# Four of the last pass's ten weight rows loaded during the second up projection, partial-sum staging moved to the fifth ring slot

**Profiler page.** One profiled execution on the slowest core, in us unless ns is written; L12 is line 12 of the kernel. 1 busy time (PEld: TensorE's weight loads), 2 busy tenths in 40 slices (PEclk: granted clock), 3 DMA queues, 4 the chain that ended last, 5 costly groups with the idle time before them and its releaser, 6 DMA issues.

```text
span 3418.0 us, 37844 instructions; the slowest of 8 cores (3400.3 to 3418.0 us)
## 1 busy us (share of the span) xinstructions
PE 3220.0 (94%) x16184; PEld 1557.6 (46%) x16184; DVE 661.0 (19%) x1049; ACT 483.0 (14%) x703; POOL 124.5 (4%) x239
## 2 busy tenths in 40 slices
PE   6889999999889999999999999999999999989974
PEld 2367446844444444444444444444444444434431
DVE  3378100043610011000000000000000000111387
ACT  2123100124630000000000000000100000000155
POOL 0000000000000000000000000000000000000000
PEclk9999999999999999999999999999999999999997
DMA  9583663514673334433435544455544445997674
GB/s 159 88 132 56 102 103 62 79 17 158 222 148 62 74 74 79 81 75 74 74 74 103 105 100 99 99 101 105 127 74 74 76 79 104 194 202 199 207 282 197
DMA packets 69718, 386.51 MB, mean 113 GB/s; under 512 B 8112, under 2 KB 8496, under 8 KB 34096
## 3 DMA queue, kind: packets, MB, share of 16 engines
q0 software_dynamic: 33840, 243.35, 41.4%
q1 hardware_dynamic: 35712, 140.73, 12.0%
HBM read 560.28 MB, written 67.11 MB: 184 GB/s over the span
## 4 chain that ended last, share of the span: by engine, by line
PE 81%; DMA 7%; DVE 4%; ACT 3%; issue 3%; DVEq 1%; SPq 0%; ACTq 0%; POOLq 0%
PE psp L564 36%; PE psp L640 23%; PE psp L386 9%; PE psp L395 6%; DMA pb_d<-stb 5%; PE psp L686 3%; PE psp L513 2%; PE psp L492 2%; DVE xc L705 1%; DVE xs L861 1%; ACT ob L1094 1%; DMA bet<-bet_d 1%; DVEq L725 1%; DVE pt L952 1%; DMA cs<-cst 1%
## 5 line engine op out<-in xcount | busy, mean ns | idle before, releaser
L564 PE MATMUL psp<-hid,wf 128*128 128x512 bf16 x5120 | 1110.9, 380 | 6.6 <-DMA wf<-Wf 5.5
L640 PE MATMUL psp<-wf,hb 128*128 128x512 bf16 x3456 | 757.4, 382 | 27.9 <-DVE stb L914 26.3
L564 PEld LDWEIGHTS psp<-hid,wf 128*128 128x128 bf16 x5120 | 501.8, 98 | 613.8 <-issue 13.6
L640 PEld LDWEIGHTS psp<-wf,hb 128*128 128x128 bf16 x3456 | 339.7, 98 | 444.3 <-issue 43.6
L905 DVE TENSOR_TENSOR hb<-rl 128x512 bf16<-128x512 bf16 x128 | 54.5, 426 | 1494.9 <-ACT rl L1121 1494.9
L386 PE MATMUL psp<-xc,w 128*128 128x512 bf16 x1024 | 231.9, 388 | 16.3 <-DVE xc L705 16.3
L640 PE MATMUL psp<-wf,moe 128*128 128x512 bf16 x1024 | 222.3, 379 | 1.6 <-DVE hb L905 1.6
L1121 ACT ACTIVATE rl<-psp 128x512 bf16<-128x512 f32 x128 | 76.4, 597 | 918.4 <-PE psp L564 918.4
L686 PE MATMUL psp<-wc,hb 128*128 128x512 bf16 x640 | 149.3, 398 | 27.0 <-DVE pt L925 27.0
L386 PEld LDWEIGHTS psp<-xc,w 128*128 128x128 bf16 x1024 | 100.4, 99 | 147.5 <-issue 33.4
L640 PEld LDWEIGHTS psp<-wf,moe 128*128 128x128 bf16 x1024 | 100.1, 98 | 122.7 <-issue 2.1
(11 more groups left out here) (142 smaller groups left out, 1499.7 us busy)
## 6 DMA issues: line engine op xcount, KB each, us to landing
wf<-Wup POOLq DMA_DIRECT2D x64, 1024.0 KB, 8.4
wf<-Wf POOLq DMA_DIRECT2D x32, 1024.0 KB, 8.8
wf<-WdA POOLq DMA_DIRECT2D x32, 1024.0 KB, 9.1
xc<-xb POOLq DMA_DIRECT2D x16, 1024.0 KB, 33.6
xs<-xn SPq DMA_DIRECT2D x8, 2048.0 KB, 9.7
y_d<-xs SPq DMA_DIRECT2D x8, 2048.0 KB, 7.7
pa_d<-sta SPq DMA_DIRECT2D x64, 256.0 KB, 8.2
stb<-pa_d SPq DMA_DIRECT2D x64, 256.0 KB, 5.9
```

Of the source, the lines that this page charges most:

```text
L564: mm = t.matmul(psp[:, f % 4], w[:, 128 * c:128 * c + 128], x[:, c] if nk == 32 else x[:, c, 512 * h:512 * h + 512], start=(c == 0), stop= ...
L640: mm = t.matmul(psp[:, tc], src[:, c, 128 * tc:128 * tc + 128], w[:, 512 * k:512 * k + 512], start=(is_start and k == 0), stop=(is_stop an ...
```

**Timings so far.**

| what | value |
|---|---|
| time, median of 3 runs | 3428.92 us (3421.43 to 3429.48) |
| the profiled execution's time | 3419.53 us |
| its span, slowest core (core 3) | 3418.0 us |
| spans of the other cores | 3400.3 to 3417.6 us |
| mean granted TensorE clock by core | 0.975 to 0.980 |
| TensorE (PE) busy in the span | 3220.0 us (94%) |
| VectorE (DVE), ScalarE (ACT) busy | 661.0 us, 483.0 us |
| bytes by GpSimd's DMA queue / the other queue | 243.35 MB / 140.73 MB |
| mean rate of the core's DMA | 113 GB/s |

**Reference program.**

```python
# hidden_states: [4, 2048, 4096]; up_w: [4096, 8192]; down_w: [8192, 4096]
h = relu(hidden_states @ up_w) ** 2
shared_out = h @ down_w
x_latent = hidden_states @ fc1_w                 # 4096 -> 2048
expert_out = x_latent @ expert_w                 # 2048 -> 2048
moe_out = expert_out * sum(routing_weights)      # top 2 of 8 gate logits
routed_out = moe_out @ fc2_w                     # 2048 -> 4096
y = layernorm(shared_out + routed_out) * gamma + beta
out = x + layernorm(y)
```

**Change tried.** Rows 6 to 9 of `wc` now lie where `moe` was (144 to 176 KB) and are loaded during the second up projection, one behind every sixth up tile; rows 0 to 5 lie at 0 to 48 KB, where `hid` was, and come one behind each third tile of output blocks 1 to 6. The eight `stb` buffers move to 64 to 80 KB, the place of ring slot 4 and `sta`; so in down B the ring has four slots, and the first reads of `pa_d` wait for the end of the up projection instead of the end of down A. `yb`, a buffer of the last pass, moves too.

```diff
 def ring_slot(n):
     ...
+    if n >= T_DB:
+        return (n - T_DB) % 4
     return (n - 2) % 5
+
+def prev_tile(n):
+    return max(m for m in range(n) if ring_slot(m) == ring_slot(n))
...
-    stb = [at(f"stb{s}", [128, 512], F32, (160 + 2 * s) * KB) for s in range(8)]
-    wc = [at(f"wc{k}", [128, H], BF16, (8 * k if k < 8 else 144 + 8 * (k - 8)) * KB) for k in range(10)]
+    stb = [at(f"stb{s}", [128, 512], F32, (64 + 2 * s) * KB) for s in range(8)]
+    wc = [at(f"wc{k}", [128, H], BF16, (8 * k if k < 6 else 144 + 8 * (k - 6)) * KB) for k in range(10)]
...
-    yb = at("yb", [128, H], F32, 160 * KB)
+    yb = at("yb", [128, H], F32, 48 * KB)
...
-                m = 0 if n == 7 else n - 5
+                m = prev_tile(n)
...
             g.dma_start(dst, src).then_inc(wf_ld[s], 16)
-            if n >= T_DB and (n - T_DB) % 3 == 2 and 1 <= (n - T_DB) // 3 <= 5:
-                fb = (n - T_DB) // 3
+            if n < T_DB and n >= T_UB and (n - T_UB) % 6 == 5 and n < T_UB + 24:
+                k = 6 + (n - T_UB) // 6
+                g.wait_ge(dn_mm, 64)
+                g.dma_start(wc[k][:], WdC[k]).then_inc(wc_ld, 16)
+            if n >= T_DB and (n - T_DB) % 3 == 2 and 1 <= (n - T_DB) // 3 <= 6:
+                k = (n - T_DB) // 3 - 1
                 g.wait_ge(f_mm, F_UB + 64)
-                g.wait_ge(dn_mm, 64)
-                for k in (2 * fb - 2, 2 * fb - 1):
-                    g.dma_start(wc[k][:], WdC[k]).then_inc(wc_ld, 16)
+                g.dma_start(wc[k][:], WdC[k]).then_inc(wc_ld, 16)
...
         for s in range(4):
             y.wait_ge(pa_st[s], 256)
-        y.wait_ge(dn_mm, 64)
+        y.wait_ge(f_mm, F_UB + 64)
         for tc in range(8):
             load_pa(0, tc)
```

**Outcome.** New time over old: 0.9927, so faster.

The kernel with the change takes 3408.17 us (median of 8 runs) against 3428.49 us for the kernel before (8 runs). The ratio of undisturbed runs is 0.9927, 95% interval 0.9899 to 0.9956, which on 3428.49 us is 25 us. (The medians contain a few executions in which one die ran at a lower clock; the ratio does not.)

The account below looks back on a forecast made before the run. It took full DMA in the second down projection, delaying partial-sum adds, to cost TensorE 38.7 us (26.3 us waits, the rest lowered clock). With 27 us expected back from 3428.49 us, it predicted 3402 us, range 3388 to 3422.

Parts of the forecast that it names:

- 27 us: Second down projection: time the change was expected to give back, out of 38.7 us lost.
- 38.7 us lost in down B: Second down projection: 1,408 matmuls take 340.4 us against 301.7 us at the undisturbed rate, so 38.7 us are lost.
- The mechanism that it named: Second down projection: full DMA delays partial-sum adds and TensorE waits; moving four of ten weight rows to the up projection relieves it.
- the partial sums' DMA time: Per output block of the second down projection: 4 MB of partial sums take about 10 us of DMA.
- The path through the partial sums: Second down projection: staging buffers' store and reload take 20 to 32 us in full DMA; adds idle 76.4 us until reloads land.
- The clock: Second down projection: beyond 26.3 us of TensorE waits, the rest of the 38.7 us goes with a clock of 0.91 to 0.94.
- The room left: Per output block of 37.7 us of matmuls: DMA demand falls from 36 to 30 us, which should fit, though not loosely.
- The costs: Second down projection: four ring slots leave about 38 us ahead against landings of 8.4 to 21.4 us; last pass unchanged.
- strongest way to no gain: Second down projection: contention survives, first partial-sum reads crowd its start, late stores stall, four slots add weight waits; ends near 3432 us.

**Why the prediction was right, and where its sizes were off.**

The forecast was 3402 us (range 3388 to 3422), faster, by giving back 27 us of an estimated 38.7 us lost in down B. The kernel came out at 0.9927 of the time before, 25 us less, which is 3403 us. The mechanism that it named is the one that the runs show; one term of its sum, the partial sums' DMA time, was too small, and that it came so near has some luck in it.

**The main cause, as measured.** Two weight rows per output block ask for more than the DMA delivers in that block's time, and TensorE pays through the partial sums: the add of a PSUM bank needs its A sum in the staging buffer, whose read needs the buffer's last store, and both stand in the crowd. The second down projection (down B) took, as the mean of eight cores:

| kernel | rows in down B | down B, us | TensorE's waits for the adds, us | GB/s moved, 2880 to 3120 us |
|---|---|---|---|---|
| before | 10, two per block | 336.6 | 24.7 | 197 |
| changed layout, loads as before | 10, two per block | 335.6 | 25.3 | 197 |
| before, the two rows of a block apart | 10, two per block | 335.2 | 23.7 | 194 |
| after | 6, one per block | 311.1 | 5.3 | 201 |
| layout of before, five slots | 8, one per block | 309.0 | 3.7 | 205 |
| changed, loads of rows left out | 0 | 303.7 | 0.0 | 182 |

Putting only the rows back into the changed kernel brought back 24.5 of the 25.5 us (311.1 to 335.6 us). With one row per block the kernel before, in its own layout, ran down B in 309.0 us although eight rows were loaded there and not six. So the change gains by thinning the rows to one per block, and its new layout is only a way to do so.

**Why two do not fit.** A block takes 303.7 / 8 = 38.0 us when nothing waits. It moves 4 MiB of partial sums and 2.75 MiB of ring tiles (the block's own weights), and one more for each row: with two rows 9.18 million bytes, which in 38.0 us is 242 GB/s; with one 214; with none 187. Measured were 194 to 197 GB/s with two rows (so the block stretches), 201 to 205 with one (a small loss, 5 to 7 us, is left) and 182 with none (no wait at all). These windows take in the edges of down B; from the last add of block 0 to that of block 5 alone the means of the eight cores were 198 to 202, 206 to 207 and 187 GB/s. Where the rate comes up against its bound, device memory or the DMA engines, no run here tells. The casting loads read twice what they write, so the traffic at device memory is higher, by an estimate about 303 GB/s in down B before (46.95 MB moved in 240 us on core 3, of which 25.74 MB are casts). The Trainium skill, "HBM Reference", section Specifications (TRN2), gives about 358 GB/s per core as the share when both cores of a domain are active; the estimate lies below it, which neither bears it out nor contradicts it.

**The path through the partial sums: right.** The forecast held that the adds were late, because a staging buffer's store and reload took too long in a crowded DMA. With no row loaded in down B the slowest store or read of a staging buffer landed in 13.6 us, against 34.5 us before, and no add waited for a read. The Trainium skill, "DMA: Bandwidth & Descriptors", section Queues, rings and completion order, says that each DMA engine takes turns between the queues that have work for it; that a load on GpSimd's queue delays stores on SyncE's queue agrees with it.

**The clock: right.** The forecast put TensorE's lost time down to 26.3 us of waits and to the lowered clock behind them. In the kernel before (core 3), an 8.4 us wait ended at 2950.6 us; us, busy of five engines, clock, DMA share, GB/s:

```profile
2940.00:2946.00 6.00, 2.21 (x11) 0.78 (x8) 0.00 (x0) 0.00 (x0) 0.00 (x0) 0.93 1.01 208
2946.00:2952.00 6.00, 1.42 (x4) 0.58 (x5) 1.45 (x3) 0.00 (x0) 0.00 (x0) 0.50 0.84 268
2952.00:2958.00 6.00, 6.00 (x22) 2.34 (x20) 0.55 (x1) 0.00 (x0) 0.00 (x0) 0.72 0.76 203
2958.00:2964.00 6.00, 6.00 (x30) 2.70 (x29) 0.00 (x0) 0.00 (x0) 1.58 (x3) 1.00 0.92 205
```

The clock falls to 0.50 (1.2 GHz) while TensorE is idle and is back at 1.00 only in the fourth stretch; the third holds 22 matmuls instead of 30. Of the 336.6 - 303.7 = 32.9 us lost on the mean core, 24.7 are waits and the other 8.2 this: on the six cores with a record of every matmul, matmuls came 8.8 us in all behind the undisturbed pace, practically all of it within 12 us of a wait's end, and with no row in down B nothing. A wait that goes away gives its clock back too.

**The loss was over-sized a little.** The forecast put it at 38.7 us, from 340.4 us on the slowest core against 301.7 us at the undisturbed matmul rate. The stage with no waits for adds takes 303.7 us, and the mean core took 336.6 us: 32.9 us. The change gave back 25.5 of them and left 7.4; the forecast of 27 came near because the over-sized loss went with an over-sized remainder, 11.7 us. No working led to the 27 itself; that it was so close is in part luck.

**The room left was mis-sized, because the partial sums were put too low.** The forecast added up DMA time per output block of 37.7 us: 15 us for the ring tiles, 5.5 for each row and about 10 for the partial sums, which makes 36 us with two rows and 30 with one. By this sum two rows would fit too, so it does not explain the loss. The traces tell the time by queue, 2880 to 3120 us (packets, MB, share of the 16 engines; q0 is GpSimd's queue, q1 the other), first in the kernel before (core 3), then with no row in down B (core 0):

```profile
q0 software_dynamic: 3705, 25.74, 63.4%
q1 hardware_dynamic: 11552, 21.04, 30.6%
...
q0 software_dynamic: 2736, 18.35, 46.5%
q1 hardware_dynamic: 13532, 24.64, 35.8%
```

One MiB of partial sums took 3.7 us of all 16 engines on both of these cores, with rows and without, and 3.5 us on the mean core of each of the six kernels; one MiB of casts took 6.1 to 6.3 us there and 5.7 to 5.8 in the up projection. So a block's 4 MiB of partial sums are 14 us and not 10, its ring tiles 17 and a row 6. By this estimate a block asks for 31 us of DMA time with no row, 37 with one and 44 with two, and has 38.0 us; two rows are 5.7 us too many in each of five blocks, about 28 of the 32.9 us lost. The shares measured, 0.81 with none and 0.92 to 0.96 with one, agree with it better than the forecast's 0.66 and 0.80. The forecast had the order right and the margin too wide; one row per block is near the edge and not well inside it.

**The costs: rightly called small.** The forecast saw the cost in a weight ring of four slots instead of five. Ring tiles landed in at most 16.1 us on the slowest core (21.4 before), and TensorE never waited for a weight; that the first partial-sum reads come later cost nothing that shows. In the second up projection the four rows raised the DMA share from 0.41 to 0.49 (100 us of it, slowest cores), and the projection took 442.2 us on every core before and after. The forecast's strongest way to no gain was that the contention survives; it did survive in part, with 5.3 us of waits.

**What to carry to other kernels.**

Where a stage streams weights and recirculates partial sums, count bytes per step over the step's undisturbed time and compare that with the rate which the DMA reached while the stage was late: 242 against about 200 GB/s told that two rows do not fit, 214 against 206 that one nearly does. DMA time added up per step does the same, if each kind of transfer has its own time per MiB, read from its own queue (here 3.5 us for the partial sums and 6.2 for the casts). Loads with no deadline in the stage (here a later pass's weights) should be spread thinly, and the surplus moved to a stage whose DMA is idle; spreading them inside an overfull block does nothing.

**What the runs showed that had not been expected.**

The DMA share hardly tells an overfull stage from one that just fits. It was 0.94 on the mean core with 24.7 us of waits, 0.96 with 3.7 us of waits (one row per block in the old layout), 0.92 with 5.3 us, and 0.81 with none. The longest landing of the partial sums' transfers does not separate them cleanly either: by core it was 28.1 to 42.5 us in the three kernels with two rows per block, 21.0 to 28.6 in the two with one and 12.2 to 13.6 without. What does separate them is the DMA time that a block asks for, an estimate of 44, 37 and 31 us, against the 38.0 us that it has.
